# State products evicted bank by bank, a ScalarE reorder, and the x transposes moved one out-projection tile later in a Mamba-2 scan

**Profiler page.** One profiled execution on the slowest core, in us unless ns is written; L12 is line 12 of the kernel. 1 busy time (PEld: TensorE's weight loads), 2 busy tenths in 40 slices (PEclk: granted clock), 3 DMA queues, 4 the chain that ended last, 5 costly groups with the idle time before them and its releaser, 6 DMA issues. The chain is left out here.

```text
span 1091.3 us, 14917 instructions
## 1 busy us (share of the span) xinstructions
PE 1032.4 (95%) x4881; PEld 814.2 (75%) x4881; DVE 735.0 (67%) x1137; ACT 436.7 (40%) x803; POOL 127.8 (12%) x179
## 2 busy tenths in 40 slices
PE   5999999999699999999768999999999999999998
PEld 2767788887476776677557888888888888888886
DVE  3782948586478777877545757476784758757466
ACT  3442434355466667666343322333231322322221
POOL 1100040000233443342200000000000000000000
PEclk9899999999799999999979999999999999999999
DMA  5763254314334434433850203011251500202001
GB/s 169 238 191 99 59 155 137 113 30 135 140 107 164 140 125 144 163 126 107 277 214 20 78 0 116 0 58 57 77 192 77 175 17 22 93 0 96 0 1 78
DMA packets 74495, 114.26 MB, mean 105 GB/s; under 512 B 5088, under 2 KB 46048, under 8 KB 74464
## 3 DMA queue, kind: packets, MB, share of 16 engines
q1 hardware_dynamic: 65632, 87.66, 24.6%
q0 software_dynamic: 8832, 26.22, 7.2%
HBM read 78.20 MB, written 35.65 MB: 104 GB/s over the span
## 5 line engine op out<-in xcount | busy, mean ns | idle before, releaser
L79 PE MATMUL ps<-gT_h,gu_h 128*128 128x512 f32 x512 | 201.0, 393 | 10.3 <-DVE gu_l L1482 6.8
L80 PE MATMUL ps<-gT_l,gu_h 128*128 128x512 f32 x512 | 200.5, 392 | 0.0
L81 PE MATMUL ps<-gT_h,gu_l 128*128 128x512 f32 x512 | 200.4, 391 | 0.0
L1550 DVE TENSOR_TENSOR hid<-sg,ps 128x512 f32<-128x512 f32 x64 | 43.8, 686 | 144.1 <-PE ps L81 95.9
L79 PE MATMUL ps<-hT_h,win_h 128*128 128x512 f32 (+1 forms) x304 | 124.2, 409 | 3.4 <-DVE hT_l L211 2.9
L80 PE MATMUL ps<-hT_l,win_h 128*128 128x512 f32 (+1 forms) x304 | 121.5, 400 | 0.0
L79 PEld LDWEIGHTS ps<-gT_h,gu_h 128*128 128x128 f32 x512 | 97.0, 190 | 31.4 <-issue 7.1
L81 PE MATMUL ps<-hT_h,win_l 128*128 128x512 f32 (+1 forms) x304 | 120.3, 396 | 0.0
L81 PEld LDWEIGHTS ps<-gT_h,gu_l 128*128 128x128 f32 x512 | 96.9, 189 | 20.3
L80 PEld LDWEIGHTS ps<-gT_l,gu_h 128*128 128x128 f32 x512 | 97.1, 190 | 20.1
L1468 ACT ACTIVATE hs_h<-hid 128x512 fp32r<-128x512 f32 x64 | 39.6, 630 | 169.1 <-DVE hid L1527 92.9
(11 more groups left out here) (188 smaller groups left out, 1750.6 us busy)
## 6 DMA issues: line engine op xcount, KB each, us to landing
xz_scratch<-stage SPq DMA_DIRECT2D x72, 256.0 KB, 2.3
ffn_raw<-w_gu SPq DMA_DIRECT2D x32, 512.0 KB, 3.2
xz<-xz_scratch SPq DMA_DIRECT2D x16, 640.0 KB, 4.4
xz<-xz_scratch SPq DMA_DIRECT2D x16, 512.0 KB, 3.6
ffn_raw<-w_down SPq DMA_DIRECT2D x16, 512.0 KB, 4.2
win_raw<-w_in SPq DMA_DIRECT2D x8, 580.0 KB, 5.1
xblk<-x POOLq DMA_DIRECT2D x4, 1024.0 KB, 7.5
wm<-w_mod POOLq DMA_DIRECT2D x4, 1024.0 KB, 6.2
```

What stands on the lines that cost most here:

```text
L79: pe.matmul(out, lh, rh, start=(start and i == 0), stop=False)
L80: pe.matmul(out, lh, rl, start=False, stop=False)
L81: last = pe.matmul(out, ll, rh, start=False, stop=(stop and i == n - 1))
L1550: dve.tensor_tensor(hid[:, j, :], sg[:, j % 2, :], up_bank[j % 2], ALU.mult)\
```

**Timings so far.**

| what | value |
|---|---|
| time, median of 3 runs | 1093.41 us (1093.28 to 1095.24) |
| profiled execution | 1092.92 us, span 1091.3 us |
| TensorE busy over the span | 1032.4 us (95%) |
| VectorE / ScalarE / GpSimd busy over the span | 735.0 / 436.7 / 127.8 us |
| stretch 284.00 to 535.00 us (the scan): TensorE / VectorE / ScalarE / GpSimd busy | 235.67 / 192.65 / 156.36 / 92.19 us of 251.00 |
| first and last start of the `off` matmuls (L1289), 16 chunks | 283.9 and 519.1 us |
| VectorE `tensor_tensor` of 128x1024 (L1039, L1054) and of 128x512 (L1071) | 1.22 and 0.69 us |

**Task.**

```python
# per chunk, 16 heads x 64 columns = 1024 columns
CB     = einsum('bclgn,bcsgn->bcgls', Cc, Bc)
Y_diag = einsum('bcgls,bgHcls,bcsgHp->bclgHp', CB, exp(segments), x*dt)
states = einsum('bcsgn,bgHcs,bcsgHp->bcgHpn', Bc, decay_states, x*dt)
state  = state * chunk_decay + states            # carried from chunk to chunk
Y_off  = einsum('bclgn,bcgHpn,bgHcl->bclgHp', Cc, state_before, exp(dA_cs))
y      = (Y_diag + Y_off + x * D_skip) * silu(z)
y      = y * rsqrt(mean(y*y) + eps) * norm_w @ out_proj_w.T
x1     = x + ga * y                              # residual
g      = layernorm(x1) * (1 + cb) + sb           # input of the feed-forward
```

**Change tried.** Three things are changed in the scan. The semaphores `off_ready`, `off_scaled`, `states_ready` and `state_made` are each split in two, one for each PSUM bank (or half of the state), and VectorE's two operations on the pair, which were 1024 columns wide, become two of 512 columns each. ScalarE modulates the g tile of chunk c-2 ahead of the first two exponents of chunk c+1. The sums-of-squares matmul and the transposes of x stand behind the seventh tile of the out projection where they stood behind the sixth. Waits on the former single semaphores (SyncE, GpSimd, `turn_x`) now name the second half's.

```diff
@@ -977,14 +977,14 @@
 
                     pool.wait_ge(sem("x_kept"), c + 1)
                     if not (isinstance(c, int) and c == 0):
-                        pool.wait_ge(sem("states_ready"), c)
+                        pool.wait_ge(sem("states_ready1"), c)
                     pool.tensor_tensor(xdl[:, :].rearrange("p (h d) -> p h d", h=NH),
                                        xtok[:, r, :].rearrange("p (h d) -> p h d", h=NH),
                                        by_head(chunk_cols(mx.left, c), HD), ALU.mult).then_inc(sem("left_weighed"), 1)
 
                 def fade(c):
 
-                    pool.wait_ge(sem("state_made"), c + 1)
+                    pool.wait_ge(sem("state_made1"), c + 1)
                     pool.tensor_tensor(faded[:, :].rearrange("p (h d) -> p h d", h=NH),
                                        state[:, :].rearrange("p (h d) -> p h d", h=NH),
                                        by_head(chunk_cols(mx.whole, c), HD), ALU.mult).then_inc(sem("state_faded"), 1)
@@ -1035,10 +1035,13 @@
                                                  op0=ALU.min, op1=ALU.mult).then_inc(sem("M_ready"), 1)
 
                 def body(c, r, prev, prev2, nxt):
-                    dve.wait_ge(sem("off_ready"), c + 1)
-                    dve.tensor_tensor(yoff[:, :].rearrange("p (h d) -> p h d", h=NH),
-                                      pair_flat.rearrange("p (h d) -> p h d", h=NH),
-                                      by_head(chunk_cols(mx.grown, c), HD), ALU.mult).then_inc(sem("off_scaled"), 1)
+                    for n in range(2):
+                        heads = slice(n * NH // 2, (n + 1) * NH // 2)
+                        dve.wait_ge(sem(f"off_ready{n}"), c + 1)
+                        dve.tensor_tensor(yoff[:, :].rearrange("p (h d) -> p h d", h=NH)[:, heads, :],
+                                          pair[:, n, :].rearrange("p (h d) -> p h d", h=NH // 2),
+                                          by_head(chunk_cols(mx.grown, c), HD)[:, heads, :], ALU.mult)\
+                           .then_inc(sem(f"off_scaled{n}"), 1)
                     if prev:
                         low_y(c - 1)
                     if nxt:
@@ -1049,9 +1052,12 @@
                     if nxt:
                         mask_decay(c + 1, 1 - r, (2, 3))
                     if nxt:
-                        dve.wait_ge(sem("states_ready"), c + 1)
                         dve.wait_ge(sem("state_faded"), c + 1)
-                        dve.tensor_tensor(state[:, :], faded[:, :], pair_flat, ALU.add).then_inc(sem("state_made"), 1)
+                        for n in range(2):
+                            cols = slice(n * 512, (n + 1) * 512)
+                            dve.wait_ge(sem(f"states_ready{n}"), c + 1)
+                            dve.tensor_tensor(state[:, cols], faded[:, cols], pair[:, n, :], ALU.add)\
+                               .then_inc(sem(f"state_made{n}"), 1)
                     if prev:
                         mean_square(c - 1)
                     if prev2:
@@ -1123,7 +1129,8 @@
                     dve.scalar_tensor_tensor(out=x1[:, r, :], in0=bank, scalar=rms[:, 0:1], in1=xres[:, r, :],
                                              op0=ALU.mult, op1=ALU.add).then_inc(sem("x1_made"), 1)
 
-                dve.memset(state[:, :], 0.0).then_inc(sem("state_made"), 1)
+                for n in range(2):
+                    dve.memset(state[:, n * 512:(n + 1) * 512], 0.0).then_inc(sem(f"state_made{n}"), 1)
                 mask_cb(0)
                 mask_decay(0, 0, range(4))
                 over_chunks(dve, body)
@@ -1197,10 +1204,10 @@
                 def body(c, r, prev, prev2, nxt):
                     if prev:
                         high_y(c - 1)
+                    if prev2:
+                        modulate_g(c - 2, r)
                     if nxt:
                         decay(c + 1, 1 - r, (0, 1))
-                    if prev2:
-                        modulate_g(c - 2, r)
                     if prev:
                         square_y(c - 1)
                     if nxt:
@@ -1247,7 +1254,7 @@
 
                 def turn_x(c, r, first=False):
                     if not first:
-                        pe.wait_ge(sem("state_made"), c + 1)
+                        pe.wait_ge(sem("state_made1"), c + 1)
                     for t in range(CT):
                         last = pe.transpose(pair_flat[:, t * P:(t + 1) * P], xz[:, r, t, :], ident[:, :])
                     last.then_inc(sem("x_turned"), 1)
@@ -1267,12 +1274,12 @@
                     pe.wait_ge(sem("y_low"), c + 1)
                     parts = [(y_h[:, t, :], y_l[:, t, :], mx.wo_h[:, t, :], mx.wo_l[:, t, :]) for t in range(CT)]
                     bank = last_out_bank if isinstance(c, int) and c == NCH - 1 else out_bank
-                    three_pass(pe, bank, parts[:6], stop=False)
+                    three_pass(pe, bank, parts[:7], stop=False)
                     pe.wait_ge(sem("squares_summed"), c + 1)
                     pe.matmul(ss_ps, ysum[:, :], ones[:, 0:1], start=True, stop=True).then_inc(sem("rms_ready"), 1)
                     if nxt:
                         turn_x(c + 2, r)
-                    three_pass(pe, bank, parts[6:], start=False).then_inc(sem("out_ready"), 1)
+                    three_pass(pe, bank, parts[7:], start=False).then_inc(sem("out_ready"), 1)
 
                 def turn_x1(c, r):
 
@@ -1284,11 +1291,10 @@
                 def body(c, r, prev, prev2, nxt):
 
                     pe.wait_ge(sem("x_kept"), c + 1)
-                    pe.wait_ge(sem("state_made"), c + 1)
+                    pe.wait_ge(sem("state_made1"), c + 1)
                     for n in range(2):
-                        last = pe.matmul(pair[:, n, :], xz[:, r, CT + 1, :], state[:, n * 512:(n + 1) * 512],
-                                         start=True, stop=True)
-                    last.then_inc(sem("off_ready"), 1)
+                        pe.matmul(pair[:, n, :], xz[:, r, CT + 1, :], state[:, n * 512:(n + 1) * 512],
+                                  start=True, stop=True).then_inc(sem(f"off_ready{n}"), 1)
                     if prev2:
                         turn_x1(c - 2, r)
                     if nxt:
@@ -1298,12 +1304,11 @@
                         cb(c + 1, 1 - r)
 
                     if nxt:
-                        pe.wait_ge(sem("off_scaled"), c + 1)
                         pe.wait_ge(sem("left_weighed"), c + 1)
                         for n in range(2):
-                            last = pe.matmul(pair[:, n, :], btok[:, :], xdl[:, n * 512:(n + 1) * 512],
-                                             start=True, stop=True)
-                        last.then_inc(sem("states_ready"), 1)
+                            pe.wait_ge(sem(f"off_scaled{n}"), c + 1)
+                            pe.matmul(pair[:, n, :], btok[:, :], xdl[:, n * 512:(n + 1) * 512], start=True, stop=True)\
+                              .then_inc(sem(f"states_ready{n}"), 1)
                     if nxt:
                         segments(c + 1, 1 - r, (2, 3))
                     if prev2:
@@ -1336,7 +1341,7 @@
                 turn_b(0, 0)
                 over_chunks(pe, body)
                 turn_x1(NCH - 2, 0)
-                pe.wait_ge(sem("off_scaled"), NCH)
+                pe.wait_ge(sem("off_scaled1"), NCH)
                 project_out(NCH - 1, 1, False)
                 pe.wait_ge(sem("g_made"), NCH - 1)
                 turn_x1(NCH - 1, 1)
```

More of the change, by code:

```diff
@@ L920, in body @@
                     if second:
-                        sp.wait_ge(sem("off_ready"), c + 1)
+                        sp.wait_ge(sem("off_ready1"), c + 1)
                         sp.wait_ge(sem("dx_made"), c + 1)
```

**Effect.** New time over old: 1.0096, so slower.

| | before | changed |
|---|---|---|
| median of four runs | 1093.8 us (1093.28 to 1095.24) | 1105.38 us (1104.18 to 1105.68) |
| profiled execution, span | 1092.92 us, 1091.3 us | 1105.68 us, 1104.1 us |
| one chunk, mean of four | 15.72 us | 16.60 us |
| VectorE / GpSimd busy over the span | 735.0 / 127.8 us | 742.3 / 135.5 us |

The changed kernel is slower: ratio 1.0096, 95% interval 1.0078 to 1.0113. A chunk is measured from one RMS inversion on GpSimd (L973) to the next, over the four chunks from 434.52 to 497.42 us before and from 441.38 to 507.77 us after. The difference of 0.88 us builds up evenly: over 12 chunks the changed kernel loses 10.5 us (from 0.1 us ahead at 309.0 to 10.35 us behind at 507.77), 2.1 us more in the last bodies of the scan (the last inversion starts at 554.60 us where it started at 542.18), and 0.4 us behind them, which makes the 12.8 us between the spans.

The account below looks back on a forecast made before the run. The prediction took GpSimd's serial work behind the RMS to bound the scan; 0.70 us added less perhaps 0.1 back, about 0.6 us in some 14 chunks, gave 1093.4 + 8 = 1101.5 us, range 1096 to 1105.

Parts of the forecast that it names:

- What bounds the scan: In the scan, GpSimd's serial work behind the RMS sets the period of 15.68 us per chunk, though GpSimd is mostly idle.
- the two waits that were removed: TensorE's waits for yoff (6.9 us over 13 chunks) and for the state at the x transposes (3.6 over 12): no net gain.
- The price of splitting VectorE's operations: VectorE pays 2 x 0.69 for each 1.22, about 0.3 us per chunk, mostly in slack.
- The seventh tile: Out-projection tile ahead of the sums-of-squares matmul: adds 0.70 us to the chain, delaying RMS through the transposes of x1.
- What comes back: Perhaps 0.1 us of the added 0.70, since y is gated earlier and ScalarE can start sooner.
- about 0.6 us in each of some 14 chunks, 8 us in all: Net loss in the scan: 0.70 us added to the chain less perhaps 0.1 us that comes back.

**Why the prediction was right in its direction and short in its size.**

**The main cause.** The change makes the kernel 11.6 us slower (1093.8 to 1105.38) because the matmul that sums the squares now stands behind the seventh out-projection tile. Of the 0.88 us that each chunk of the scan lost, about 0.61 run through a collision of VectorE and GpSimd that this shift brings about. With that one matmul put back behind the sixth tile, and the transposes of x left where the change put them, the changed kernel fell to 1096.89 us, 8.5 us less; with both put back it took 1094.33 us, the time of the kernel before (1094.38 us beside these runs). With the seventh tile alone added to the kernel before it took 1102.74 us.

**What bounds the scan** was named rightly. GpSimd is busy 135.5 us of a span of 1104.1, but its work behind the RMS is serial: it inverts the RMS, fades the state, weighs x, and only then inverts the layer norm's deviation, on which the centring, the transposes of x1, the modulation, the next out projection and so the next sums of squares hang. The trace shows the delay arriving: TensorE waits 2.17 us for the centred x1 in a chunk, where it waited 0.61.

**No gain from the two waits that were removed**: right. The bank split and the earlier modulation without the seventh tile measured a ratio of 1.000 (0.9988 to 1.0011). TensorE no longer waits for yoff but, one matmul group later, for the exponents that now come behind the modulation (14.5 us over 12 chunks of that run). A wait was moved along TensorE's own list. The out projection needs what ScalarE makes in a row, the cast of y, two exponents and the modulation, and these take 3.41 us in the new order (498.51 to 501.92 us) and 3.42 in the old one (489.05 to 492.47). The price of splitting VectorE's operations was put too high: two of 512 columns take 1.28 us (L1041) where one of 1024 took 1.22, not 2 x 0.69.

**The seventh tile** was priced at 0.70 us, the distance of two tiles in the trace. From the first load of the out projection to the sums of squares it is 4.90 us where it was 4.07, that is 0.83 more. The tile itself is 0.70 of it, as forecast: with the seventh tile alone the way took 4.77 us. The other 0.13 go with the other two parts of the change, which alone took 4.20: the first tile's loads now follow directly on other work and take 0.70 us (502.08 to 502.78) where they took 0.57 after a wait (492.53 to 493.10).

**What comes back** was put at 0.1 us; it is 0.48. In the kernel before ScalarE, done with centring, waits 0.47 us for the gated y before it casts it (at 489.05 us). With x1 centred later, y is long gated and that wait is gone, so the way from the transposes of x1 to the out projection shrinks from 3.90 to 3.42 us. With the seventh tile alone it was 3.46 us, so most of it is not the work of the other two parts.

**The step that failed** is the sum "about 0.6 us in each of some 14 chunks, 8 us in all": a chunk lost 0.88 us, and a term was missing. While the RMS comes later, y is gated 1.04 us earlier against it: only one tile of 0.70 us instead of two now stands between the transposes of x and y, and the wait of 0.29 us for the state ahead of the transposes is gone. In the kernel before the two engines met like this:

```profile
486.30 0.18 POOL L959 TENSOR_TENSOR rstd_s<-mv_s,eps 128x1 f32<-128x1 f32 x1
...
486.99 0.69 DVE L1079 TENSOR_TENSOR y<-dx,xz 128x512 f32<-128x512 f32 x1 [0.18 <-DVE dx L1071]
```

VectorE's first gating multiplication, which started 0.69 us after GpSimd's first small operation (486.99 against 486.30 us), now starts 0.35 us before it (495.45 against 495.80), and that operation, of 0.18 us, ends only when the multiplication does (496.43 against 496.38) and takes 0.63 us. GpSimd's part of the chain, 5.99 and 6.07 us in turn before, grew to 6.59. With the gating changed to read one of its operands from PSUM, and nothing else moved, the operation took 0.18 us again, GpSimd's part of the chain 5.99 us, a chunk 15.99 us instead of 16.60, and the kernel 1098.83 us; the same edit left the kernel before at a ratio of 0.9989 (0.9975 to 1.0003). So of the 0.88 us per chunk about 0.61 run through this collision and about 0.27 are the later RMS itself, less what comes back. The other wrong term, 0.1 for the 0.48 us that came back, hid part of this: with it right and the collision still missing, the sum would have been 0.70 - 0.48 = 0.22 us per chunk. That the forecast of 1101.5 us was only 3.9 us short of 1105.38 is in part luck.

The Trainium skill ("SBUF — State Buffer", section "Who interferes with whom") states that a VectorE instruction with two SBUF inputs contends with a GpSimd instruction that reads SBUF, that the port pair they share is an exclusive lock for which the order of issue decides who blocks, and that a VectorE instruction with at most one SBUF input, outside the two-port modes, does not contend with GpSimd. The traces agree on the operands: 0.63 us beside the multiplication of two SBUF tensors, 0.18 us beside the same multiplication with one of them in PSUM. One pair does not fit: such a multiplication that started at 497.02 us, while GpSimd's power ran, was not blocked and took its usual 0.69 us.

**What stays open.** The last bodies of the scan lose 2.1 us beyond the 12 even chunks (0.7 us with the seventh tile alone), and 0.4 us go behind them. GpSimd's power takes 1.10 us in one of these bodies (L965, at 541.85 us) where 0.55 is usual, beside a multiplication that starts at the same time; the rest was not taken apart. The 0.10 us per chunk by which the whole change is longer than the seventh tile alone (16.60 and 16.50) lies between the transposes of x1 and the next sums of squares (0.13 more in the out projection, 0.04 less ahead of it); which of the other two parts brings it was not isolated. The size of the collision, 0.61 us per chunk, is that of one trace, of a run of 1099.61 us; three of the ten runs with the gating from PSUM took 1095.2 to 1095.3 us, and the reason is not known.

**What to carry to other kernels.**

Find the closed chain of one iteration and add up its links before pricing a move; an engine that is 12% busy can hold the whole loop if its operations are serial and something small stands behind them. A result that feeds such a chain belongs as early as its inputs allow, ahead of filler work; filling a 0.3 us wait with a 0.7 us tile in front of it cost 8 us. When a move shifts two engines against each other, list which of their instructions will now run at the same moment and what each reads.

**What the runs showed of the hardware that had not been expected.**

A tiny operation can pay for a long one. GpSimd operations on 128x1 values, 0.18 to 0.19 us each, took 0.63 us in the changed kernel, and 0.73 and 0.61 us with only the sums of squares put back, when they started within VectorE's multiplication of two SBUF tensors (0.93 us in the first case, 0.69 in the others). They took 0.18 us within the addition of a PSUM and an SBUF tensor (486.12 to 486.81 us in the kernel before). It goes the other way too: the multiplication took 0.93 us when it started during GpSimd's 1.89 us weighing of x. But a multiplication that started at 497.02 us, while GpSimd's power ran from 496.78 to 497.34 us, took its usual 0.69 us, and the power its usual 0.56: the overlap of two spans alone is not yet a collision.
